# Storing a scan's two rows side by side instead of element by element, with the C product shared out anew between VectorE and GpSimd

### Which function is being tuned?

```python
xc = silu(conv(x @ W_in.T))                 # 8192 x 1024; z is the other half
delta = softplus(dlt @ W_dt.T + b_dt)
A = -exp(A_log)
deltaA  = exp(delta[..., None] * A)
deltaBx = delta[..., None] * Bm[:, :, None, :] * xc[..., None]
def step(h, inp):
    dA, dBx, c = inp
    h = dA * h + dBx
    return (h, einsum('bdn,bn->bd', h, c))
y = scan(step, ...) + xc * D
y = (y * silu(z)) @ W_out.T
x = x + ga * y
# then: layer norm, and w_down(silu(w_gate h) * (w_up h)), all with FP4 rounding
```

### What does the change do?

`slot` and `du` held the two rows of a pair interleaved, element by element ([T, 2]); now each row is contiguous ([2, T]). GpSimd's two products therefore read a B or C row twice over as an outer repeat, where each of its elements was read twice in succession. VectorE's scan and C product, ScalarE's copy of the last state and TensorE's transposes address a contiguous row where they addressed every second element. `DVE_C` grows from 37 to 44 units, so that GpSimd makes 20 C products in a chunk and not 27. The tables of steps and the banks are rearranged: the same pieces of work, at other positions.

```diff
 BANK = {
-    ("c", 0): 0, ("c", 1): 0, ("c", 2): 0, ("c", 3): 0, ("c", 4): 1, ("c", 5): 1, ("c", 6): 0, ("c", 7): 0,
+    ("c", 0): 1, ("c", 1): 0, ("c", 2): 0, ("c", 3): 0, ("c", 4): 1, ("c", 5): 1, ("c", 6): 0, ("c", 7): 1,
...
 POOL_STEPS = {
-    4: [("du", 1, 0)], 12: [("newton", 0, 1)], 27: [("du", 2, 0)], 43: [("du", 3, 0)], 59: [("du", 0, 1)],
+    4: [("du", 1, 0)], 13: [("newton", 0, 1)], 21: [("du", 2, 0)], 45: [("du", 3, 0)], 60: [("du", 0, 1)],
 }
...
 DVE_C = (
-    1, 2, 3, 5, 8, 10, 11, 12, 15, 16, 20, 21, 22, 24, 25, 27, 28, 31, 32, 34, 35, 38, 39, 41, 42, 43, 45, 48, 51, 52,
-    53, 56, 57, 58, 60, 61, 63,
+    1, 2, 3, 4, 7, 8, 9, 11, 12, 14, 15, 16, 19, 20, 21, 22, 24, 26, 27, 28, 30, 31, 34, 35, 36, 38, 39, 40, 42, 43,
+    44, 45, 47, 48, 50, 52, 53, 55, 57, 58, 59, 60, 61, 63,
 )
...
-            du = sb("du", [P, 2, T, 2])
-            slot = sb("slot", [P, SLOTS, T, 2])
+            du = sb("du", [P, 2, 2, T])
+            slot = sb("slot", [P, SLOTS, 2, T])
...
             def two(row):
-                return row.unsqueeze(2).to_broadcast((P, T, 2))
+                return row.unsqueeze(1).to_broadcast((P, 2, T))
...
-                        pool.tensor_tensor(du[:, p % 2, :, :].rearrange("p t b -> p b t"), delta[:, p % 2, :, :], xc[c.parity][:, 2 * p:2 * p + 2, :],
+                        pool.tensor_tensor(du[:, p % 2, :, :], delta[:, p % 2, :, :], xc[c.parity][:, 2 * p:2 * p + 2, :],
                                            ALU.mult).then_inc(S["u_ready"], 1)
...
-                            act.activation(state[:, 2 * p:2 * p + 2, n], slot[:, u % SLOTS, T - 1, :], ACT.Copy).then_inc(S["state_saved"], 2)
+                            act.activation(state[:, 2 * p:2 * p + 2, n], slot[:, u % SLOTS, :, T - 1], ACT.Copy).then_inc(S["state_saved"], 2)
...
-                        d, h = decay[u % 2][:, i, :], slot[:, u % SLOTS, :, i]
+                        d, h = decay[u % 2][:, i, :], slot[:, u % SLOTS, i, :]
                         dve.tensor_tensor_scan(d if u in DVE_C else h, d, h, state[:, 2 * p + i, n:n + 1],
                                                ALU.mult, ALU.add).then_inc(S["scan_done"], 1)
...
-                        op = dve.tensor_tensor(slot[:, u % SLOTS, :, i], decay[u % 2][:, i, :], c_row[:, u % BC_RING, :], ALU.mult)
+                        op = dve.tensor_tensor(slot[:, u % SLOTS, i, :], decay[u % 2][:, i, :], c_row[:, u % BC_RING, :], ALU.mult)
...
-                                op = pe.matmul(y_ps[i][:, s, :], slot[:, u % SLOTS, s * P:(s + 1) * P, i], ident[:, :],
+                                op = pe.matmul(y_ps[i][:, s, :], slot[:, u % SLOTS, i, s * P:(s + 1) * P], ident[:, :],
```

More of the change, by code:

```diff
@@ L45 @@
 PE_STEPS = {
[11 rows of a table removed]
[11 rows of a table added]
 }
 ACT_STEPS = {
[L59 to L74, removed]
+    0: [("z_out", 3, 0), ("ln_sum", 0, 1)], 1: [("z_out", 4, 0)], 2: [("ln_sum", 1, 1), ("y_out", 7, -1)],
@@ new lines @@
+    3: [("softplus", 1, 0), ("y_out", 6, -1)], 4: [("ln_sum", 2, 1), ("z_out", 5, 0), ("ln_sum", 3, 1)],
+    7: [("z_out", 6, 0), ("ln_square", 0, 1), ("ln_square", 1, 1)], 9: [("ln_square", 2, 1), ("xd", 2, 0)],
+    11: [("residual", 0, -1), ("ln_square", 3, 1)], 12: [("xd", 3, 0), ("seed", 0, 1)], 13: [("z_out", 7, 0)],
+    14: [("ln_apply", 0, 1)], 15: [("residual", 1, -1), ("ln_apply", 1, 1)], 16: [("softplus", 2, 0)],
+    19: [("ln_apply", 2, 1), ("y_out", 1, 0)], 20: [("y_out", 0, 0), ("ln_apply", 3, 1), ("residual", 2, -1)],
@@ new lines @@
+    21: [("silu_z", 0, 0)], 22: [("h_out", 2, 1)], 25: [("residual", 3, -1), ("h_out", 1, 1)],
+    26: [("h_out", 0, 1), ("h_out", 3, 1)], 27: [("in_out", 0, 1)], 28: [("in_out", 1, 1)],
+    31: [("conv_out", 0, 1), ("conv_out", 1, 1)],
+    34: [("xd", 4, 0), ("in_out", 2, 1), ("xd", 5, 0), ("y_out", 2, 0), ("y_out", 3, 0)], 35: [("in_out", 3, 1)],
+    36: [("conv_out", 2, 1)], 38: [("in_out", 4, 1)], 39: [("softplus", 3, 0)], 40: [("conv_out", 3, 1)],
+    43: [("in_out", 5, 1)], 44: [("xd", 6, 0), ("conv_out", 4, 1)], 46: [("conv_out", 5, 1)],
@@ L75 @@
+    48: [("in_out", 6, 1), ("in_out", 7, 1), ("xd", 7, 0)], 51: [("conv_out", 6, 1), ("y_out", 4, 0)],
+    52: [("y_out", 5, 0), ("conv_out", 7, 1)], 53: [("silu_x", 0, 1)], 54: [("z_out", 0, 1)], 56: [("x_out", 0, 1)],
+    58: [("softplus", 0, 1)], 61: [("xd", 0, 1)], 62: [("z_out", 1, 1), ("z_out", 2, 1)], 63: [("xd", 1, 1)],
 }
 DVE_STEPS = {
-    (4, 1): [("gate", 6, -1)], (5, 0): [("gate", 7, -1)], (21, 0): [("gate", 0, 0)], (31, 0): [("gate", 1, 0)],
-    (36, 0): [("gate", 2, 0)], (49, 0): [("gate", 3, 0)], (52, 0): [("gate", 4, 0), ("gate", 5, 0)],
@@ L79 @@
-    (56, 1): [("x_low", 0, 1)],
+    (4, 0): [("gate", 6, -1)], (5, 1): [("gate", 7, -1)], (21, 0): [("gate", 0, 0)], (33, 1): [("gate", 1, 0)],
+    (37, 0): [("gate", 2, 0)], (49, 1): [("gate", 3, 0)], (51, 1): [("gate", 4, 0)], (53, 0): [("gate", 5, 0)],
+    (56, 0): [("x_low", 0, 1)],
 }
 POOL_STEPS = {
-    4: [("du", 1, 0)], 12: [("newton", 0, 1)], 27: [("du", 2, 0)], 43: [("du", 3, 0)], 59: [("du", 0, 1)],
+    4: [("du", 1, 0)], 13: [("newton", 0, 1)], 21: [("du", 2, 0)], 45: [("du", 3, 0)], 60: [("du", 0, 1)],
@@ L85 @@
 SP_STEPS = {
[L86 to L92, removed]
+    0: [("load_xr", 3, -1)], 1: [("load_win", 14, 0), ("load_xr", 2, -1)], 6: [("load_win", 15, 0)],
+    11: [("load_xr", 1, -1)], 13: [("load_win", 0, 1)], 14: [("save_x1", 0, -1)], 17: [("load_win", 1, 1)],
+    18: [("load_xr", 0, 0)], 26: [("load_win", 2, 1)], 29: [("load_win", 3, 1)],
+    34: [("load_win", 4, 1), ("load_win", 5, 1)], 35: [("save_x1", 2, -1)], 42: [("save_x1", 1, -1)],
+    43: [("load_win", 6, 1)], 46: [("load_win", 7, 1), ("load_win", 8, 1)],
+    51: [("load_win", 9, 1), ("save_x1", 3, -1), ("load_win", 11, 1), ("load_win", 10, 1)], 53: [("load_x", 0, 2)],
+    57: [("save_bc", 0, 1)], 60: [("load_win", 13, 1)], 62: [("load_win", 12, 1)],
 }
 DVE_C = (
-    1, 2, 3, 5, 8, 10, 11, 12, 15, 16, 20, 21, 22, 24, 25, 27, 28, 31, 32, 34, 35, 38, 39, 41, 42, 43, 45, 48, 51, 52,
-    53, 56, 57, 58, 60, 61, 63,
+    1, 2, 3, 4, 7, 8, 9, 11, 12, 14, 15, 16, 19, 20, 21, 22, 24, 26, 27, 28, 30, 31, 34, 35, 36, 38, 39, 40, 42, 43,
+    44, 45, 47, 48, 50, 52, 53, 55, 57, 58, 59, 60, 61, 63,
 )
@@ L294, in prep_rows @@
                 if b < SLOTS // 2:
-                    return slot[:, 2 * b:2 * b + 2, :, :].rearrange("p a t b -> p (a t b)")
+                    return slot[:, 2 * b:2 * b + 2, :, :].rearrange("p a b t -> p (a b t)")
                 b -= SLOTS // 2
@@ L314, in prep_save @@
                                   prep_rows(r)[:, col:col + n * m].rearrange("p (a d) -> p a d", a=n)).then_inc(prep_saved[r], 16)
-            VECTORS = (("mix", 2, du[:, :, :, :].rearrange("p a (q t) b -> p (a q) (t b)", q=2)),
+            VECTORS = (("mix", 2, du[:, :, :, :].rearrange("p a b t -> p (a b) t")),
                        ("gate", 5, delta[:, :, :, :].rearrange("p a b t -> p (a b) t")),
```

### What did one profiled run look like?

One profiled execution on the slowest core, in us unless ns is written; L12 is line 12 of the kernel. 1 busy time (PEld: TensorE's weight loads), 2 busy tenths in 40 slices (PEclk: granted clock), 3 DMA queues, 4 the chain that ended last, 5 costly groups with the idle time before them and its releaser, 6 DMA issues. The chain is left out here.

```text
span 5055.5 us, 67079 instructions
## 1 busy us (share of the span) xinstructions
PE 4777.8 (95%) x21964; PEld 3378.4 (67%) x21964; DVE 4679.2 (93%) x5284; ACT 3323.9 (66%) x6941; POOL 3734.1 (74%) x1818
## 2 busy tenths in 40 slices
PE   7799999999999999999999999968999999999999
PEld 3556556565565655665656566556888888888888
DVE  7999999999999999999999999996888888888887
ACT  2777878778777777787877878765444444444442
POOL 5999999999999999999999999993222232222321
PEclk9899999999999999999999999979999999999999
DMA  6556565666656666566666666653011010110100
GB/s 246 192 199 195 198 204 193 208 195 198 206 194 201 199 200 200 192 203 200 200 202 197 196 205 193 193 175 123 32 34 36 32 32 32 35 35 32 32 32 30
DMA packets 402673, 745.77 MB, mean 148 GB/s; under 512 B 44083, under 2 KB 44211, under 8 KB 402198
## 3 DMA queue, kind: packets, MB, share of 16 engines
q1 hardware_dynamic: 401590, 738.08, 44.9%
q0 software_dynamic: 736, 3.41, 0.2%
HBM read 698.05 MB, written 43.26 MB: 147 GB/s over the span
## 5 line engine op out<-in xcount | busy, mean ns | idle before, releaser
L718 POOL TENSOR_TENSOR slot<-du,b_row 128x1024 f32<-128x1024 f32 x1024 | 2173.3, 2148 | 1.0 <-PE y_ps L1189 0.9
L1051 DVE TENSOR_TENSOR_SCAN decays<-decays,state,slot 128x512 f32<-128x512 f32 x1184 | 1450.9, 1270 | 33.9 <-POOL slot L718 26.0
L918 ACT ACTIVATE decays<-delta,rate 128x512 f32<-128x512 f32 x2048 | 1375.2, 685 | 39.1 <-DVE slot L999 0.7
L1189 PEld LDWEIGHTS y_ps<-ident,slot 128*128 128x128 f32 x8192 | 1051.8, 208 | 167.5 <-issue 119.4
L1189 PE MATMUL y_ps<-ident,slot 128*128 128x128 f32 x8192 | 1070.2, 286 | 38.0 <-POOL slot L725 30.6
L1051 DVE TENSOR_TENSOR_SCAN slot<-decays,state,slot 128x512 f32<-128x512 f32 x864 | 1046.8, 1263 | 38.7 <-ACT decays L918 23.2
L1112 PE MATMUL work_ps<-h_t,win 128*128 128x512 f32 x2048 | 951.5, 613 | 122.9 <-ACT delta L854 70.8
L725 POOL TENSOR_TENSOR slot<-slot,c_row 128x1024 f32<-128x1024 f32 x432 | 928.0, 2148 | 81.3 <-ACT state L907 80.9
L1575 POOL TENSOR_TENSOR hq<-hid,qinv 128x1408 f32<-128x1408 f32 x63 | 163.5, 2595 | 1001.4 <-DVE qinv L1601 1001.4
L1112 PEld LDWEIGHTS work_ps<-h_t,win 128*128 128x128 f32 x2048 | 389.6, 197 | 576.0 <-issue 485.6
L1058 DVE TENSOR_TENSOR slot<-decays,c_row 128x512 f32<-128x512 f32 x1184 | 750.9, 676 | 0.0
(11 more groups left out here) (274 smaller groups left out, 7379.5 us busy)
## 6 DMA issues: line engine op xcount, KB each, us to landing
b_row<-b_c_rows SPq DMA_DIRECT2D x1024, 256.0 KB, 4.0
c_row<-b_c_rows SPq DMA_DIRECT2D x1024, 256.0 KB, 3.8
win<-in_w_in SPq DMA_DIRECT2D x256, 256.0 KB, 4.5
xt<-in_x SPq DMA_DIRECT2D x16, 1024.0 KB, 5.6
xr<-in_x SPq DMA_DIRECT2D x64, 256.0 KB, 5.3
x_after_mamba<-xr SPq DMA_DIRECT2D x64, 256.0 KB, 4.2
xa<-x_after_mamba SPq DMA_DIRECT2D x64, 256.0 KB, 3.0
xres<-x_after_mamba SPq DMA_DIRECT2D x64, 256.0 KB, 2.7
```

The costliest lines, as they stand in the source:

```text
L718: pool.tensor_tensor(slot[:, u % SLOTS, :, :], du[:, p % 2, :, :], two(b_row[:, u % BC_RING, :]), ALU.mult).then_inc(S["ub_ready"], 1)
L918: act.activation(decay[u % 2][:, i, :], delta[:, p % 2, i, :], ACT.Exp, scale=rate[:, 2 * p + i, n:n + 1]).then_inc(S["decay_ready"], 1)
L1051: dve.tensor_tensor_scan(d if u in DVE_C else h, d, h, state[:, 2 * p + i, n:n + 1], ALU.mult, ALU.add).then_inc(S["scan_done"], 1)
L1189: op = pe.matmul(y_ps[i][:, s, :], slot[:, u % SLOTS, s * P:(s + 1) * P, i], ident[:, :], is_transpose=True, start=False, stop=(n == N - 1 ...
```

### How fast was the old version?

| | before |
|---|---|
| time, median of three | 5058.03 us |
| profiled execution: own time, span | 5057.29 us, 5055.5 us |
| busy over the span: TensorE, VectorE, ScalarE, GpSimd | 4777.8, 4679.2, 3323.9, 3734.1 us |
| GpSimd's B products: number, first start, last start | 1024, 128.8 us, 3430.5 us |
| mean granted TensorE clock | 0.979 |

### What was predicted before the run?

VectorE and GpSimd bound the scan stage together before, VectorE alone after: 209.5 us busy plus 4 us of waits make a 213.5 us chunk, 109 to 120 us more over 16 chunks. Predicted 5172 us, between 5135 and 5205 us.

### Did it help?

Run time went up by 1.5%.

The kernel after takes 5133.3 us (5132.0 to 5133.8), the kernel before 5057.7 us beside it: 1.0149 times as long, 95% interval 1.0132 to 1.0167, or 76 us more. That is slower, as forecast, but by two thirds of the forecast 114 us, and 2 us under the range. The profiled execution spans 5130.3 us.

A forecast was written before the change was run, and what follows sets the result against it.

The forecast's parts named there:

- the one product whose operands already lay that way: GpSimd, scan stage: two contiguous rows by a row repeated whole take 2.360 us, so each of 84 products costs about 0.21 us more.
- both sums of the prediction: Scan stage, busy time a chunk: VectorE 201.2 plus 8.3 gives 209.5 us; GpSimd 200.9 plus 3.0 gives 204 us.
- VectorE gains nothing from contiguous rows: VectorE, scan stage: no saving expected, as interleaved and contiguous result writes both cost 1.18 us a scan.
- the strongest way to end faster: VectorE saves 13 us a chunk, GpSimd keeps 2.15 us; chunk about 203, kernel about 5000 us; faster by over 0.2%: 0.06.
- the waits: VectorE, scan stage: with GpSimd 5 us ahead, waits shrink from 5.5 to about 4 us a chunk.
- ScalarE, the transposes and the rearranged steps have room: Other work beside VectorE and GpSimd: claimed to have room; no size given.
- the 114 us of its point: Whole kernel: predicted 5172 us, from chunks 6.8 to 7.5 us longer, 109 to 120 us over 16 chunks.

### Why the prediction had the direction right and the size wrong

**Main cause of the 76 us.** The new layout makes each of GpSimd's products 10% dearer, and the change pays for that on VectorE. In each chunk (one of 16 stretches of 512 time steps, 64 units of work) VectorE makes the C product of seven more units itself, 14 more instructions of 0.595 us. Its busy time rose from 201.5 to 209.4 us in a chunk that had taken 206.5 us. With the longer list alone put into the kernel before, with rows still interleaved and GpSimd's products at 2.14 us, the time was 5152.2 us, 93 us more than before. VectorE's busy time was then 209.6 us a chunk, the same as after the whole change.

**Why the shift was needed at all.** The prediction said that a GpSimd product would rise from 2.148 to 2.360 us, by the one product whose operands already lay that way. It measured 2.368 us. With the layout changed alone and the shorter list of VectorE's units kept, GpSimd was busy for 99.5% of ten chunks and the kernel took 5303.7 us. So the layout makes GpSimd dearer by 10%, the list passes the excess to VectorE, and both sums of the prediction held: VectorE 209.5 us a chunk forecast and 209.4 measured, GpSimd 204 and 205.3.

**VectorE gains nothing from contiguous rows.** The prediction expected this, and named the contrary as the strongest way to end faster. A scan took 1.17 us and a product 0.595 us from start to start, where they took 1.18 and 0.595 us before. (For that contrary case it gave a chunk of about 203 us; its own terms, 209.5 less 13 with 4 us of waits, come to 200.5 us.)

**The step that failed: the waits, and "ScalarE, the transposes and the rearranged steps have room".** The prediction let VectorE's waits shrink from 5.5 us a chunk, read from a single chunk, to 4 us, a figure for which it gave no working. Over ten chunks they were 5.0 us before and 2.3 us after. Its terms of 209.5 us busy and 4 us of waits make a chunk 6.8 us longer, 109 us in all; the 114 us of its point is the middle of 109 to 120, and no term gives the upper end. With 1.7 us less of waits in each of 16 chunks, 27 us, the 109 become 82 us, and 81 us were measured in the scan stage. Two things that the prediction dismissed shorten the waits.

- TensorE's transposes load `slot` as their weights, and a load of 128 contiguous elements takes 141 ns where one at every second element takes 209 ns, 512 loads a chunk. With the loads alone made to step over every second element again, waits rose to 3.7 us a chunk and the time to 5158.4 us, 25 us more. TensorE did not set the pace, but it had little of the room that the prediction gave it: its matmuls were busy for 196 us of a chunk of 206.5 us before the change. With the strided loads the pieces that it makes for ScalarE and VectorE came later, and ScalarE's lateness reached VectorE also through GpSimd.
- The rearranged tables, which place the other work between the units. With the tables and banks of the kernel before under the new layout and list, waits were 5.0 us a chunk and the time was 5192.3 us, 59 us more than with the new ones, 10 of them ahead of the scan stage. Which of the moved steps or banks does it was not tried.

**A term that was missing: the preparation.** The prediction took all that lies outside the scan stage as fixed. Before the change VectorE waited 9.8 us for a load of `w_down` there; after it that wait is gone and the stage starts 9.2 us earlier. In five kernels with the old tables, whatever their layout and list, that wait was 9.8 to 10.3 us and the stage's first B product started at 129 to 130 us; in three with the new tables the wait is gone and it started at 119 to 120 us. So the tables do it. The trace and the tables say how: the old ones issue the fourth tile of `w_down` ahead of the third, which VectorE needs first, so the third is issued at 101.4 us, where the new ones issue it at 83.7 us. No run changed that order alone. Behind the stage 3.0 us were added, and no run asked why. The 81.0 us of the stage, less 9.2 and with 3.0 more, are the 74.8 us by which the profiled execution grew.

**The account.** 5058.9 us before; 5152.2 with the longer list (93 more); 5192.3 with the layout too (40 more, though VectorE's busy time stays: GpSimd's busy time rises from 187 to 205 us a chunk, VectorE's waits for its B products from 3.7 to 25.9 us in ten chunks, and all its waits from 2.9 to 5.0 us a chunk); 5133.3 with the tables too (59 less). The parts depend on the order in which they are made: with the new tables and list in place, the layout takes 22 us off, from 5155.3 to 5133.3 us, because the shorter weight loads (25 us) outweigh the rest of the layout (3 us), GpSimd's dearer products among it. The tables alone in the kernel before were not tried.

### What carries over to other kernels?

Where two engines are level, a change that makes one dearer can be shared out between both: price the dearer instruction by a row whose operands already lie in the new way, move the work until the two are level again, and count it on the engine that receives it. Then look at every other reader of a buffer whose layout changes, also on engines that do not set the pace, as their lateness is paid in waits: here 68 ns on each of TensorE's 512 loads a chunk, most of it overlapped, came to 25 us in 16 chunks. Do not take a rearranged table of steps as free of effect: here it was worth 59 us under the new layout and list, and whether it would help the old ones was not tried. Read the stretch ahead of the loop as well as the loop.

### What did the runs show of the hardware?

A weight load of 128x128 float32 took a median of 141 ns from contiguous elements and 209 ns at a stride of two elements, in four kernels each, one pair of which differs in that stride alone. The Trainium skill, page SBUF — State Buffer, section Specifications (TRN2), asks for two hits in each line of 16 bytes for full bandwidth, and has each cross to a new line pay a penalty. A stride of two float32 still has the two hits, but crosses to a new line twice as often. The loads took half as long again, so two hits a line did not keep TensorE's weight loads at full speed; VectorE's scans and products took the same time either way.

A GpSimd product of 128x1024 float32 with a repeated row took 2.15 us with the two elements of a time step side by side and the row's element taken twice in succession, 2.31 us with that order over rows 2048 bytes apart, and 2.37 us with contiguous rows one after the other. The smooth walk through memory was the dearest of the three. Where no row is repeated, writing side by side or apart made no difference: GpSimd's product for `du`, from two contiguous operands, took 2.375 us when it wrote every second element and 2.373 us when it wrote contiguous rows.
